# Factorisation loop of a convolutional network: four chunks in rotation, three PSUM pairs, paired updates, unrolled

### Which function is being tuned?

```python
def nnmf_conv(x, w):
    wp = jnp.abs(w); wp = wp / jnp.maximum(wp.sum(axis=(1, 2, 3), keepdims=True), EPS)
    wt = transpose_kernel(wp, HEADS)                       # 3x3, 6 groups
    x = x / jnp.maximum(x.sum(axis=1, keepdims=True), EPS)
    h = jnp.full((x.shape[0], cout, x.shape[2], x.shape[3]), 1.0 / cout, x.dtype)
    def step(h, _):
        recon = conv2d(h, wt, HEADS)
        nu = x / jnp.maximum(recon, EPS)
        h = h * conv2d(nu, wp, HEADS)
        h = h / jnp.maximum(h.sum(axis=1, keepdims=True), EPS)
        return (h, None)
    h, _ = lax.scan(step, h, None, length=ITERS)           # ITERS = 25
    return h
```

### What does the change do?

Four chunks ("lanes") rotate instead of two, so 2 rounds of 100 slots. `hf`, `xs`, `acc` and `sr` exist four times; `hh` and `hl` stay at two sets, used by the slot's number modulo 2. The reconstructions rotate over three PSUM pairs; `P2` has two banks instead of three, and `PS` lies in a bank of the second pair, so that the first matmul of a sum waits for the low part of the next slot's group 4, and the reconstruction of group 1 waits for `sum_back`. The update works on two groups at once, and normalisation and splits on three units of two groups. The weights are stored without the index for near and far (24 tiles of 128x128 turned instead of 48). The loop is unrolled; waits are on constants. The orders of all engines are new, and operations lag up to four slots.

```diff
-        self.w1 = sb("w1", [128, 2, 2, 2, GROUPS, 128], F16)
+        self.w1 = sb("w1", [128, 2, 2, GROUPS, 128], F16)
...
-        P1 = [ctx.enter_context(nc.psum_tensor(f"nn_P1{i}", [128, 2, 512], F32)) for i in range(2)]
-        P2 = ctx.enter_context(nc.psum_tensor("nn_P2", [128, 3, 512], F32))
-        PS = ctx.enter_context(nc.psum_tensor("nn_PS", [128, 512], F32))
+        P1 = [ctx.enter_context(nc.psum_tensor(f"nn_P1{i}", [128, 2, 512], F32)) for i in range(3)]
+        P2 = ctx.enter_context(nc.psum_tensor("nn_P2", [128, 2, 512], F32))
+        PS = P1[1][:, 0, :]
-        UNIT = (slice(0, 1), slice(1, 2), slice(2, 4), slice(4, 6))
+        UNIT = (slice(0, 2), slice(2, 4), slice(4, 6))
@@ gpsimd
-                add(pool, i0, 1); low(pool, i1, 1); add(pool, i0, 2); low(pool, i1, 2); add(pool, i0, 3); add(pool, i0, 4)
-                normalise(pool, i1, 3); low(pool, i1, 3); normalise(pool, i0, 1); normalise(pool, i0, 0); normalise(pool, i0, 2)
-                low(pool, i0, 0)
+                normalise(pool, at(b, 2), 0); add(pool, at(b, 1), 3); add(pool, at(b, 1), 4); low(pool, at(b, 3), 1); add(pool, at(b, 0), 1)
+                normalise(pool, at(b, 2), 2); low(pool, at(b, 3), 2); low(pool, at(b, 2), 0); add(pool, at(b, 0), 2)
+                normalise(pool, at(b, 1), 1)
@@ scalar, split
-                    need(e, h_norm[n], count(it, 1, 1))
+                    need(e, h_norm[n], i + 1)
+                    need(e, recon, 6 * (i + SETS) + g.stop)
@@ scalar, step
-                logarithm(act, i0, 0); nu_high(act, i0, 0); logarithm(act, i0, 1); nu_high(act, i0, 1); logarithm(act, i0, 2)
-                nu_high(act, i0, 2); clamp_sum(act, i1); split(act, i2, 3); log_sum(act, i1); exp_sum(act, i1); logarithm(act, i0, 3)
-                nu_high(act, i0, 3); logarithm(act, i0, 4); nu_high(act, i0, 4); split(act, i1, 0); logarithm(act, i0, 5)
-                nu_high(act, i0, 5); split(act, i1, 1); split(act, i1, 2)
+                nu_high(act, at(b, 1), 3); split(act, at(b, 4), 2); logarithm(act, at(b, 1), 4); nu_high(act, at(b, 1), 4)
+                split(act, at(b, 3), 0); logarithm(act, at(b, 1), 5); nu_high(act, at(b, 1), 5); clamp_sum(act, at(b, 2))
+                log_sum(act, at(b, 2)); exp_sum(act, at(b, 2)); logarithm(act, at(b, 0), 0); nu_high(act, at(b, 0), 0)
+                logarithm(act, at(b, 0), 1); nu_high(act, at(b, 0), 1); logarithm(act, at(b, 0), 2); nu_high(act, at(b, 0), 2)
+                logarithm(act, at(b, 0), 3); split(act, at(b, 3), 1)
@@ vector, update
-                    e.tensor_tensor(hf[c][:, g, :], P2[:, g % 3, :], hf[c][:, g, :], ALU.mult).then_inc(h_raw, 1)
+                    e.tensor_tensor(h, P2[:, :, :], h, ALU.mult).then_inc(h_raw, 1)        # h: groups 2p and 2p + 1
@@ vector, step
-                weigh(dve, i0, 0); update(dve, i1, 3); residual(dve, i0, 0); nu_low(dve, i0, 0); update(dve, i1, 4); weigh(dve, i0, 1)
-                update(dve, i1, 5); weigh(dve, i0, 2); residual(dve, i0, 1); nu_low(dve, i0, 1); residual(dve, i0, 2); nu_low(dve, i0, 2)
-                weigh(dve, i0, 3); sum_back(dve, i1); refine_sum(dve, i1); residual(dve, i0, 3); nu_low(dve, i0, 3); weigh(dve, i0, 4)
-                update(dve, i0, 0); update(dve, i0, 1); weigh(dve, i0, 5); residual(dve, i0, 4); nu_low(dve, i0, 4); residual(dve, i0, 5)
-                update(dve, i0, 2); nu_low(dve, i0, 5)
+                weigh(dve, at(b, 1), 1); update(dve, at(b, 2), 1); weigh(dve, at(b, 1), 2); residual(dve, at(b, 1), 1)
+                weigh(dve, at(b, 1), 3); nu_low(dve, at(b, 1), 1); residual(dve, at(b, 1), 2); update(dve, at(b, 2), 2)
+                nu_low(dve, at(b, 1), 2); weigh(dve, at(b, 1), 4); residual(dve, at(b, 1), 3); nu_low(dve, at(b, 1), 3)
+                residual(dve, at(b, 1), 4); nu_low(dve, at(b, 1), 4); weigh(dve, at(b, 1), 5); update(dve, at(b, 1), 0)
+                residual(dve, at(b, 1), 5); nu_low(dve, at(b, 1), 5); weigh(dve, at(b, 0), 0); sum_back(dve, at(b, 2))
+                refine_sum(dve, at(b, 2)); residual(dve, at(b, 0), 0); nu_low(dve, at(b, 0), 0)
@@ tensor, recon_near
-                need(e, nu_lo, count(it, 6, k - 1))
+                need(e, nu_lo, 6 * i + k - 2)
+                if k == 1:
+                    need(e, s_back, i - 1)
@@ tensor, sum_up
-                need(e, summed, count(it, 4, 4))
+                need(e, summed, 4 * i + 4)
+                need(e, nu_lo, min(6 * i + 11, 6 * SLOTS))
@@ tensor, step
-                recon_near(pe, i0, 0); recon_far(pe, i0, 0, True); corr_near(pe, i1, 2, 0); corr_near(pe, i1, 2, 1); recon_near(pe, i0, 1)
-                corr_far(pe, i1, 2, 0, False); corr_far(pe, i1, 2, 1, False); recon_far(pe, i0, 1, False); recon_near(pe, i0, 2)
-                recon_far(pe, i0, 2, True); sum_up(pe, i1); recon_near(pe, i0, 3); recon_far(pe, i0, 3, True); corr_near(pe, i0, 0, 0)
-                corr_near(pe, i0, 0, 1); corr_far(pe, i0, 0, 0, True); recon_near(pe, i0, 4); corr_far(pe, i0, 0, 1, False)
-                recon_far(pe, i0, 4, False); recon_near(pe, i0, 5); recon_far(pe, i0, 5, True); corr_near(pe, i0, 1, 0)
-                corr_near(pe, i0, 1, 1); corr_far(pe, i0, 1, 0, True); corr_far(pe, i0, 1, 1, False)
+                recon_near(pe, at(b, 1), 1); corr_far(pe, at(b, 2), 1, 1, False); recon_far(pe, at(b, 1), 1, False)
+                recon_near(pe, at(b, 1), 2); recon_near(pe, at(b, 1), 3); recon_far(pe, at(b, 1), 2, False)
+                recon_far(pe, at(b, 1), 3, False); corr_near(pe, at(b, 2), 2, 0); corr_near(pe, at(b, 2), 2, 1)
+                corr_far(pe, at(b, 2), 2, 0, True); corr_far(pe, at(b, 2), 2, 1, False); recon_near(pe, at(b, 1), 4)
+                recon_far(pe, at(b, 1), 4, True); corr_near(pe, at(b, 1), 0, 0); corr_near(pe, at(b, 1), 0, 1); recon_near(pe, at(b, 1), 5)
+                corr_far(pe, at(b, 1), 0, 0, False); recon_far(pe, at(b, 1), 5, False); corr_far(pe, at(b, 1), 0, 1, False)
+                recon_near(pe, at(b, 0), 0); sum_up(pe, at(b, 2)); recon_far(pe, at(b, 0), 0, False); corr_near(pe, at(b, 1), 1, 0)
+                corr_near(pe, at(b, 1), 1, 1); corr_far(pe, at(b, 1), 1, 0, True)
```

More of the change, by code:

```diff
@@ L150, in nnmf @@
         sem = lambda n: ctx.enter_context(nc.semaphore("nn_" + n))
+        LANES = 4
+        ROUNDS = NIMG // (LANES * CHUNK)
+        ROUND = LANES * ITERS
+        SLOTS = ROUNDS * ROUND
+        SETS = 2
+        PAIRS = GROUPS // 2
         w1 = fw.w1
-        w2 = sb("w2", [128, 2, 2, 2, GROUPS, 128], F16)
+        w2 = sb("w2", [128, 2, 2, GROUPS, 128], F16)
         ident = sb("ident", [128, 128], F16)
         blk = sb("blk", [128, 8, GC])
[L155 to L158, removed]
+        hf = [sb(f"hf{c}", [128, GROUPS, A_COLS]) for c in range(LANES)]
+        hh = [sb(f"hh{u}", [128, GROUPS, A_COLS], F16) for u in range(SETS)]
+        hl = [sb(f"hl{u}", [128, GROUPS, A_COLS], F16) for u in range(SETS)]
+        xs = [sb(f"xs{c}", [128, GROUPS, 2, 2 * NB_B]) for c in range(LANES)]
         nh_flat = sb("nh", [128, GROUPS * B_COLS], F16)
@@ L195, in PT @@
             return bank.bitcast(F16)[:, 0:512]
+        TURNS = 4 * GROUPS // 4
         hi16 = np.float16(H_SCALE / CH)
         hi, lo = (float(np.array([v, v], np.float16).view(np.float32)[0]) for v in (hi16, H_SCALE / CH - float(hi16)))
[L200 to L207, removed]
@@ L209, in back @@
-        def back(t, k, b, lag):
-            k, i = k + (b - lag) // SLOTS, (b - lag) % SLOTS
-            return (t, k, i) if t is not None or 0 <= k < PAIRS else None
-        def only(f):
[L214 to L221, removed]
+        lane = lambda i: i % LANES
@@ L223, in need, with at @@
+        first = lambda i: i % ROUND < LANES
+        last = lambda i: i % ROUND >= ROUND - LANES
+        final = lambda i: i >= SLOTS - LANES
+        def at(b, lag):
+            return b - lag if 0 <= b - lag < SLOTS else None
+        def only(f):
+            return lambda e, i, *a: f(e, i, *a) if i is not None else None
         def need(e, sem, n):
-            if not (isinstance(n, int) and n <= 0):
+            if n > 0:
                 e.wait_ge(sem, n)
-        chunk = lambda it: it[2] % 2
@@ L238, in pair @@
[L238 to L248, removed]
@@ L250, in _ @@
-            for u in (0, 1):
-                for g in range(GROUPS):
[L252 to L257, removed]
+                    if r:
+                        e.wait_ge(weighed, 6 * (ROUND * r - LANES + c) + g + 1)
+                    j = 2 * (LANES * r + c)
+                    e.dma_start(xs[c][:, g, :, :], x_dram[j:j + 2, g].rearrange("i p n -> p i n")).then_inc(x_loaded[c], 16)
@@ new lines, in store_h @@
+            def store_h(e, c, r):
+                for n in range(len(UNIT)):
+                    e.wait_ge(h_norm[n], ROUND * (r + 1) - LANES + c + 1)
+                j = 2 * (LANES * r + c)
+                for g in range(GROUPS):
```

(140 more changed lines are left out.)

121 lines of the change are left out of this document (56 added, 65 removed).

### What does the profiler show before the change?

How to read it: one execution, slowest core, us unless ns; L and a number is a source line. 1 busy time by engine, 2 the same in 40 slices (tenths; PEclk the granted TensorE clock), 3 DMA queues, 4 the chain that set the end, 5 groups by cost and what they waited for, 6 DMA issues and landing times. The chain is left out here.

```text
span 6491.8 us, 228345 instructions
## 1 busy us (share of the span) xinstructions
PE 5992.2 (92%) x96819; PEld 3494.0 (54%) x96819; DVE 5290.4 (81%) x8009; ACT 3756.2 (58%) x5658; POOL 4722.1 (73%) x3268
## 2 busy tenths in 40 slices
PE   6999999999599999989999998999999999998898
PEld 3444444444355556555565555555565665565344
DVE  5676676766688888888888888888888888888677
ACT  3545555554266666656666655666665666665676
POOL 2444444444188888888888888888888888888577
PEclk9999999999799999999999999999999999999899
DMA  1111111111100000010000010000001000000322
GB/s 35 43 56 45 49 48 53 48 49 42 46 3 3 3 3 3 3 46 3 3 3 3 3 36 13 3 3 3 3 3 46 3 3 3 3 3 12 100 80 64
DMA packets 115659, 157.63 MB, mean 24 GB/s; under 512 B 30513, under 2 KB 79953, under 8 KB 114769
## 3 DMA queue, kind: packets, MB, share of 16 engines
q1 hardware_dynamic: 114768, 144.37, 7.8%
HBM read 53.67 MB, written 52.79 MB: 16 GB/s over the span
## 5 line engine op out<-in xcount | busy, mean ns | idle before, releaser
L323 ACT ACTIVATE nn_yy<-nn_P 128x612 f32<-128x612 f32 x1200 | 817.0, 681 | 1612.7 <-DVE nn_P L379 1594.6
L445 PE MATMUL nn_P<-nn_hh,fw_w 64*64 64x256 f16 x38400 | 1530.9, 273 | 216.4 <-DVE nn_nl L390 107.4
L291 POOL TENSOR_TENSOR nn_hf<-nn_hf,nn_sr 128x512 f32<-128x512 f32 (+1 forms) x800 | 1439.8, 1820 | 155.1 <-DVE nn_sr L412 155.1
L302 POOL TENSOR_TENSOR nn_hl<-nn_hf,nn_hh 128x512 f16<-128x512 f32 (+1 forms) x768 | 1266.9, 1650 | 312.4 <-ACT nn_hh L335 304.1
L445 PEld LDWEIGHTS nn_P<-nn_hh,fw_w 64*64 64x64 f16 x38400 | 1017.5, 106 | 831.1 <-issue 661.9
L452 PE MATMUL nn_P<-nn_nh,nn_w 64*64 64x512 f16 x19200 | 1316.1, 379 | 77.3 <-DVE nn_nl L390 8.8
L379 DVE SCALAR_TENSOR_TENSOR nn_P<-nn_P,nn_xs 128x612 f32<-128x612 f32 x1200 | 960.9, 801 | 229.0 <-PE nn_P L445 205.2
L385 DVE TENSOR_TENSOR nn_P<-nn_P,nn_nh 128x612 f32<-128x612 f32 x1200 | 960.6, 801 | 212.4 <-ACT nn_nh L328 206.0
L445 PE MATMUL nn_P<-nn_hl,fw_w 64*64 64x256 f16 x19200 | 992.7, 270 | 5.1 <-issue 4.7
L390 DVE SCALAR_TENSOR_TENSOR nn_nl<-nn_P,nn_nh 128x612 f16<-128x612 f32 x1200 | 952.8, 794 | 34.4
L328 ACT ACTIVATE nn_nh<-nn_yy 128x612 f16<-128x612 f32 x1200 | 856.2, 714 | 37.9
(11 more groups left out here) (225 smaller groups left out, 7757.5 us busy)
## 6 DMA issues: line engine op xcount, KB each, us to landing
xn_scratch<-at_xb SPq DMA_DIRECT2D x128, 114.8 KB
nn_xs<-xn_scratch SPq DMA_DIRECT2D x48, 306.0 KB, 3.0
at_x<-in_x SPq DMA_DIRECT2D x32, 384.0 KB, 3.8
x_scratch<-at_x SPq DMA_DIRECT2D x64, 192.0 KB, 2.1
h_scratch<-nn_hf SPq DMA_DIRECT2D x48, 256.0 KB, 2.9
ml_xt<-x_scratch SPq DMA_DIRECT2D x32, 384.0 KB, 4.2
ml_ht<-h_scratch SPq DMA_DIRECT2D x128, 96.0 KB
out<-ml_ot SPq DMA_DIRECT2D x64, 192.0 KB, 3.3
```

The source lines that it names most:

```text
L291: e.tensor_tensor(hf[c][:, g, :], hf[c][:, g, :], sr[c][:, :].unsqueeze(1).broadcast_to((128, g.stop - g.start, A_COLS)), ALU.mult).then_i ...
L302: e.tensor_tensor(hl[c][:, g, :], hf[c][:, g, :], hh[c][:, g, :], ALU.subtract).then_inc(h_lo[n], 1)
L323: e.activation(half(yy[k % RING][:, :]), Pv[k % 2], ACT.Ln).then_inc(logged, 1)
L445: return pe.matmul(out[:, 0:AC, rows_y] if near else out[:, 1:BC, rows_y], w1[rows, wp, a, 1 if near else 0, k, cols], (hh, hl)[dp][u][row ...
```

### How long did it take before?

| | |
|---|---|
| time, median of 3 runs | 6489.25 us (6487.97 to 6491.06) |
| profiled execution, span | 6491.8 us |
| PE (TensorE matmul) busy | 5992.2 us, 92% |
| DVE (VectorE) busy | 5290.4 us, 81% |
| POOL (GpSimd) busy | 4722.1 us, 73% |
| ACT (ScalarE) busy | 3756.2 us, 58% |
| granted TensorE clock | full speed in nearly all slices |

### Faster or slower?

Faster: a run takes 4.9% less time than it did.

The changed kernel takes 6171.05 us (median of 4 runs, 6166.37 to 6177.33) against 6490.16 us for the kernel before beside it: a ratio of 0.951, 95% interval 0.950 to 0.952, or 319 us less. The profiled execution's span is 6166.7 us. ScalarE's last exponential of the factorisation starts at 5996.6 us before and at 5673.9 us after, 323 us earlier, and the stage's first logarithm starts 3.4 us earlier (1742.6 against 1746.0 us). So about 319 us come from the 200 slots, 1.6 us each. The part behind the stage is about 2 us shorter.

What follows compares the result with a forecast made beforehand. TensorE, VectorE and GpSimd each had about 18.3 to 18.6 us of work per slot; with 1 us waiting, 19.6 instead of 21.2 us over 200 slots saves 320 us, plus a few at the start: 6165 us, range 6060 to 6310.

Steps and rivals of the forecast that it cites:

- Drains, 1.1 us per slot: TensorE in the factorisation: six drains per slot become three, each leaving the weight load idle 0.38 us; about 1.1 us less.
- The third PSUM pair, counted as half a microsecond of waiting: TensorE's once-per-slot 0.52 us wait for an earlier group's residual: a third pair lets it run one group further ahead.
- VectorE, 0.2 us less by paired updates: VectorE in each slot: six updates of 681 ns become three of twice the width, saving perhaps 0.2 us.
- GpSimd 0.3 us less by wider operations: GpSimd in each slot: two normalisations of 1271 ns become one of 2368 ns, low parts likewise; 0.3 us less.
- One microsecond of waits per slot, put down to the borrowed bank and the wait around group 5: Waiting above the engines' work: sum borrows a reconstruction bank, one update before group 5's residual; 1 us per slot.
- Four chunks, "the latency is off the loop": Factorisation loop: with four chunks the latency of the sum and the normalisation is off the loop; no size given.

### Why was the prediction right, and which of its steps missed?

The forecast was 6165 us with a period of 19.6 us per slot; measured were 6171.05 us and 19.56 us, after 21.2 us before.

The main cause of the 319 us gained is TensorE's new order of work, which rests on a third PSUM pair. In it other reconstructions stand between the near and far half of a group, where the old order had a drain, and a reconstruction waits for the low part of a group one further back. TensorE's busy time fell from 19.7 to 18.65 us per slot and its idle time from 1.5 to 0.9 us. Of the 1.65 us saved, about 0.9 us is three drains less, by the distance between starts in the two traces. Against this stands a loss of about 0.45 us per slot that the prediction hadn't seen: VectorE's `refine_sum`, the last of the operations that invert the channel sum, with two operands in SBUF, is stretched in some slots by GpSimd's making of a low part (the fp16 rest of the new `h`). That the total came out within 6 us of the forecast is in part luck: 1 us per slot had been set aside for the borrowed bank and for group 5, the bank took at most about 0.13 us of it, and some of the rest covered a loss put down to nothing.

**Drains, 1.1 us per slot: right in kind, too large in size.** The prediction said that three of six drains per slot fall away, 0.38 us each, and that TensorE's own time becomes shorter by that. The 0.38 us is the idle time of the weight load. The matmuls behind a drain start only 0.30 us later: the far half of a reconstruction starts 0.95 to 0.97 us after its near half with a drain between them, and 0.65 to 0.66 us without. So three drains are 0.9 us. With three drains put back into the changed kernel, everything else kept, it took 6418.34 us: 247 of the 319 us gained are gone, 1.24 us per slot. But in that run `refine_sum` was stretched in nearly every slot (154 of 157, mean 2485 ns) instead of in a third of them (55 of 168, mean 1339 ns), so the 247 us aren't the price of the drains alone. Estimated from the two traces, the drains are 70 to 150 us of them and the rest goes with the stretching; the exact split is open.

**The third PSUM pair, counted as half a microsecond of waiting: too small a role.** The prediction let the pair take away a wait of 0.52 us per slot for an earlier group's low part, and subtracted a part of it from TensorE's busy time of 19.7 us, in which no wait is contained; 19.7 less 1.1 is 18.6, not 18.3, and 18.65 was measured. The wait is gone in the slots with a short `refine_sum`; the others bring it back to 0.38 us per slot on average. Above all, the pair is what makes it possible to leave the drains out. The changed kernel cut back to two pairs, with orders altered to fit them, took 7788.01 us; TensorE waited 893.5 us for low parts instead of 64.3. And the kernel before, with three of its drains covered by half correlations but its two pairs kept, took 7014.39 us, 517 us longer than untouched, as the cover itself had to wait. So the gain is not "three drains less" that could be had by covering them within two pairs as these runs did: it is other reconstructions put between a group's near and far halves, for which the third pair is there. Whether some other order for two pairs would do is open.

**VectorE, 0.2 us less by paired updates: the saving is real and shows in no time.** With six updates instead of three wide ones the changed kernel took 6177.69 us against 6171.05, inside the spread of both. VectorE's busy time did not fall to about 18.6 us per slot all the same: it was 18.8 and became 18.7 us (95.8% of 19.56), as `refine_sum` took 0.63 us more.

**GpSimd 0.3 us less by wider operations: this step failed.** Its busy time went from 18.5 to 18.7 us per slot (95.8% of 19.56), not down. The low part grew from 2138 to 2287 ns and VectorE's `refine_sum` from 705 to 1339 ns. The cause is shown: with its intermediate in PSUM, so that the VectorE operation had one SBUF input, both were back at 2134 and 691 ns. So the two shut each other out: a `refine_sum` that began 0.48 us after a low part of 2.14 us ended 0.54 us after that one's usual end. In the kernel before no row shows this, since GpSimd stood waiting for `refine_sum` in every slot (123.0 us in 165 waits), and `refine_sum` took at most 0.74 us. The Trainium skill, "SBUF — State Buffer", section "SBUF: two separate sides", says that a VectorE operation with two SBUF inputs and a GpSimd operation that reads SBUF exclude each other for the whole instruction; the trace agrees, with 2.20 us for a `refine_sum` that began 0.48 us after a low part of 2.14 us. The prediction could have had the term from there.

**What this shutting out costs: put at nothing, about 0.45 us per slot.** Right behind `refine_sum` VectorE makes the low part of the next slot's weighed input for group 0, and TensorE waits for that one ahead of the reconstruction of group 3. In the changed kernel the 55 of 168 slots with a `refine_sum` longer than 1.5 us took 20.49 us, with 1.14 us of that wait, and the other 113 took 19.11 us, with none. That is 1.38 us in a third of the slots, some 90 us over the 200 slots. It is an estimate from the trace: no run takes the stretching away and leaves all else as it is.

**One microsecond of waits per slot, put down to the borrowed bank and the wait around group 5: right in size, largely by luck.** The sum lies in a PSUM bank of the second reconstruction pair, so the reconstruction of group 1 waits until VectorE has read it. TensorE stands idle 0.9 us per slot (19.56 less 18.65 busy). Of this 0.38 us is the wait behind `refine_sum`, which the prediction didn't have. The wait for the borrowed bank is at most about 0.13 us as far as the profile shows: TensorE stood 22.1 us in 169 slots ahead of reconstructions without a cause that the profile shows, which is where the wait for the bank appears once it is lengthened. VectorE does wait 62.3 us in 169 slots for the high part ahead of a residual, that of group 5, 0.37 us each; what it costs the whole is not shown. That the bank matters when it is held longer is shown by two runs. With the first matmul of group 1 waiting for one more operation of 0.7 us, and `refine_sum` reading its intermediate from PSUM, so that GpSimd no longer stretches it, the kernel took 6241.5 us, and TensorE's wait without a shown cause was 137.2 us. With the same wait and the intermediate left in SBUF, it took 6411.38 us and 226.7 us. In that second run the slots with a short `refine_sum` took 19.97 us, as all slots of the first did (19.96), and the stretched ones 22.53 us; a part of the 22.53 may be TensorE's clock, granted at 0.98 instead of 1.00 in a stretch of 1000 us.

**Four chunks, "the latency is off the loop": not tested by itself.** The new order makes the last correlation and the sum of a slot in the same step in which the reconstruction of the slot two further on begins, so it can't run with two chunks. The kernel before never shows TensorE waiting for a normalised `h`; that four chunks are needed is argued from the order, and what they would bring alone stays open. Nor was the unrolling of the loop tested by itself. With three drains put back, which leaves the four chunks, the third pair, the paired operations and the unrolling in place, the kernel was 79 us faster than the kernel before beside it, and it had the stretched `refine_sum` in nearly every slot.

### What carries over to other kernels?

Where TensorE is near its limit, look at what each drain costs, by how much later the next matmuls start and not by the idle time of the weight load, and whether independent matmuls can stand in its place. First count the PSUM buffers that such an order needs: cover that must itself wait for the result of the loop made the kernel 8% slower. A buffer lent out for a short chain should be held for as few operations as possible. When an engine that used to wait becomes busy all the time, look for operations of another engine that it now excludes. An operation whose mean duration has grown may be long in some iterations only; compare the iterations of each kind, and do so for an experiment too, since a small edit can move two operations onto each other and change more than it was meant to.

### What did the runs show of the hardware?

A VectorE operation of 128x512 with two fp32 SBUF inputs took 0.69 us alone (median in the kernel before) and up to 2.72 us beside GpSimd operations on SBUF; the GpSimd operation of 128x1024 went from 2.14 to as much as 2.65 us. With one of the VectorE inputs in PSUM they took 0.69 and 2.12 to 2.15 us throughout. A VectorE operation that met a GpSimd operation already under way ended about 0.54 us after that one's usual end (0.85, 1.41 and 2.20 us long, the later it began in it the shorter). A drain of TensorE between two halves of 24 short matmuls (64x64 weights, 256 columns) left the weight load idle for 0.38 us and made the second half start 0.30 us later (0.95 to 0.97 us after the first instead of 0.65 to 0.66).
